# Two state-space scans: the first block-diagonal operand multiplied out on chip, the first decays issued ahead of the first copies, and a second buffer for output rows

### Which function is being tuned?

```python
DI, N, DT_RANK, D_CONV = 1024, 16, 64, 4

def step(h, inp):                       # h: 4 x 1024 x 16, for each of 1024 tokens
    dt_t, B_t, C_t, u_t = inp
    dA = jnp.exp(dt_t[:, :, None] * A)
    h = h * dA + (dt_t * u_t)[:, :, None] * B_t[:, None, :]
    y = jnp.einsum('bdn,bn->bd', h, C_t)
    return (h, y)
_, ys = jax.lax.scan(step, h0, seq)
y = jnp.transpose(ys, (1, 0, 2)) + u * D_param
y = y * jax.nn.silu(z)
y = jnp.einsum('bsd,ed->bse', y, out_proj_w)
# layer 2:  x + gate[:, None, :] * y
# layer 3:  x + gate[:, None, :] * y[:, inv_perm]
```

### What was edited?

The first `Bd` of each scan stage is no longer cleared and filled by small transfers. One transfer brings the raw B values of the first half (128 x 256 values) into a part of the tile `o`. VectorE makes a mask of 128 x 32 from the identity with two small additions, and `spread` writes the whole buffer as values times mask, in eight pieces of 128 x 1024 elements, each counted, so that TensorE's first eight products wait for one piece each. VectorE then clears the second `Bd`, which is filled by transfers as before. ScalarE's first decay is issued ahead of its first four copies. SyncE no longer waits at the start. In the layer-3 scan the idle tile `x` is the second buffer for output rows, and each of the two buffers has its own count of stores; layer 2 keeps one buffer.

```diff
@@ -1798,10 +1798,16 @@
                                                   "y_full", "gated", "A_in")}
         s.update({"o_" + n: core.count("out_" + n) for n in ("turned", "copied", "made", "gated")})
         s.update({"last_" + n: core.count("last_" + n) for n in ("turned", "copied")})
+        raw_in = core.stage_stored[6]
+        raw, diag, pairs = o[:, 0:NC * NS], o[:, NC * NS:NC * NS + TC], o[:, NC * NS + TC:NC * NS + 3 * TC]
+        SPREAD = 8
         crep_in = core.slot_in[0:4]
         bd_in, dt_in, dT_in = core.input_in[0:2], core.input_in[2:4], core.slot_in[4:6]
         z_in, uD_in, og_in, x_in, gt_in = core.stage_full[0:5]
-        g_out, o_out, Wo_in = core.stage_stored[0], core.stage_stored[1], core.consts_in
+        g_out, Wo_in = core.stage_stored[0], core.consts_in
+        rows_o = [o] if residual is not None else [o, x]
+        o_out = [core.stage_stored[1], core.stage_stored[7]][:len(rows_o)]
+        o_of = lambda n: rows_o[n % len(rows_o)]
         w = lambda eng, n, value: eng.wait_ge(s[n].handle, s[n].at(value))
         BLOCKS, HALF_UNITS = B * 2 * IB, IB * UNITS
         UNITS_ALL, TILES = BLOCKS * UNITS, B * TT
@@ -1823,6 +1829,8 @@
         def _(sp):
             def load_B(half, rows):
                 b, th = half // 2, half % 2
+                if half == 1:
+                    w(sp, "cleared", SPREAD + 1)
                 for t in rows:
                     sp.dma_start(Bd[th][t::TC, :, t, :],
                                  scr["Bcol"][b, th, :, t].rearrange("j c (k n) -> j (c k) n", n=NS)).then_inc(bd_in[th].handle, 16)
@@ -1893,7 +1901,8 @@
 
             def store_o(n):
                 w(sp, "o_gated", n + 1)
-                sp.dma_start(dst[n // TT, n % TT * P:(n % TT + 1) * P, :], o[:]).then_inc(o_out.handle, 16)
+                sp.dma_start(dst[n // TT, n % TT * P:(n % TT + 1) * P, :], o_of(n)[:]
+                             ).then_inc(o_out[n % len(o_out)].handle, 16)
 
             def load_kept(b):
 
@@ -1907,19 +1916,17 @@
                     sp.dma_start(kept_of(b, part), kept[b, part * HALF:(part + 1) * HALF, :].rearrange("(k p) d -> p k d", p=P)
                                  ).then_inc(kept_in[b % 3].handle, 16)
 
+            sp.dma_start(raw, scr["Bcol"][0, 0].rearrange("j t c e -> (j t) (c e)")).then_inc(raw_in.handle, 16)
             sp.dma_start(A[:], scr["A"][layer - 2].rearrange("i p e -> p i e")).then_inc(s["A_in"].handle, 16)
             load_dt(0)
             if permuted is not None:
                 sp.dma_start(idx[:], perm).then_inc(s["A_in"].handle, 16)
             load_dT(0)
             load_C(0, 0)
-            w(sp, "cleared", 1)
-            load_B(0, range(0, TC, 2))
             for q in range(1, 4):
                 load_C(0, q)
             load_dT(1)
             load_dt(1)
-            w(sp, "cleared", 2)
             for blk in range(BLOCKS + IB + 2):
                 half, m = blk // IB + 1, blk % IB
                 tile = (blk - IB - 1) // 2
@@ -2010,8 +2019,10 @@
                 j = blk % 2
                 if n % 8 == 0:
                     pe.wait_ge(dT_in[j].handle, dT_in[j].at(64 * (blk // 2 + 1)))
-                    if m == 0:
-                        pe.wait_ge(bd_in[th].handle, bd_in[th].at(16 * TC * (b + 1)))
+                    if m == 0 and b + th >= 1:
+                        pe.wait_ge(bd_in[th].handle, bd_in[th].at(16 * TC * (b + th)))
+                if n < SPREAD:
+                    w(pe, "cleared", n + 1)
                 if n >= 1:
                     w(pe, "laid", n)
                 for c in range(4):
@@ -2144,10 +2155,6 @@
                     first = group % 2 * GS
                     nc.scalar.copy(carry[:, m, first:first + GS], h[group % 3][:, :, HALF - 1]).then_inc(s["carried"].handle, 1)
 
-            w(act, "cleared", 1)
-            for t in range(1, TC, 2):
-                act.dma_start(Bd[0][t::TC, :, t, :],
-                              scr["Bcol"][0, 0, :, t].rearrange("j c (k n) -> j (c k) n", n=NS)).then_inc(bd_in[0].handle, 16)
             act.wait_ge(s["A_in"].handle, s["A_in"].at(16 if permuted is None else 32))
             def decay(k):
                 blk, p = k // UNITS, k % UNITS
@@ -2177,10 +2184,11 @@
                     dst_, src_ = gTl[:, :, IB - 1, :], turn_bank[0]
                 nc.scalar.copy(dst_, src_).then_inc(s["last_copied"].handle, 1)
 
+            decay(0)
             for n in range(4):
                 lay(n)
             for k in range(LOOP):
-                if k < UNITS_ALL:
+                if 1 <= k < UNITS_ALL:
                     decay(k)
                 if k + 4 < UNITS_ALL:
                     lay(k + 4)
@@ -2211,16 +2219,17 @@
                 w(dve, "o_made", n + 1)
                 if n % TT == 0:
                     dve.wait_ge(gt_in.handle, gt_in.at(16 * (n // TT + 1)))
-                if n >= 1:
-                    dve.wait_ge(o_out.handle, o_out.at(16 * n))
+                if n >= len(o_out):
+                    stores = o_out[n % len(o_out)]
+                    dve.wait_ge(stores.handle, stores.at(16 * (n // len(o_out))))
                 made = O[:] if n < REST else late[n - REST]
                 if residual is None:
-                    nc.vector.tensor_tensor(o[:], made, gt[:], ALU.mult).then_inc(s["o_gated"].handle, 1)
+                    nc.vector.tensor_tensor(o_of(n)[:], made, gt[:], ALU.mult).then_inc(s["o_gated"].handle, 1)
                 else:
                     nc.vector.tensor_tensor(made, made, gt[:], ALU.mult).then_inc(core.vector_step.handle, 1)
                     dve.wait_ge(core.vector_step.handle, core.vector_step.at(n + 1))
                     dve.wait_ge(x_in.handle, x_in.at(16 * (n + 1)))
-                    nc.vector.tensor_tensor(o[:], made, x[:], ALU.add).then_inc(s["o_gated"].handle, 1)
+                    nc.vector.tensor_tensor(o_of(n)[:], made, x[:], ALU.add).then_inc(s["o_gated"].handle, 1)
 
             def recur(k):
                 blk, p = k // UNITS, k % UNITS
@@ -2235,10 +2244,27 @@
                     nc.vector.tensor_tensor_scan(of, a[(2 * k + i) % 3][:], of, first, ALU.mult, ALU.add
                                                  ).then_inc(s["scanned"].handle, 1)
 
-            for k in range(2):
-                zeros = zero_eps[:, 1:2].broadcast_to([P, NC * TC * NS])
-                nc.vector.tensor_copy(Bd[k][:].rearrange("p c t n -> p (c t n)").bitcast(F32R), zeros
-                                      ).then_inc(s["cleared"].handle, 1)
+            def spread(n):
+
+                tt, first = n % 4, n // 4 * GS
+                values = raw.rearrange("p (a o n) -> p a o n", o=1, n=NS)[:, tt::4, :, first:first + GS]
+                places = diag.rearrange("p (o t q) -> p o t q", o=1, q=1)
+                shape = [P, NC // 4, TC, GS]
+                nc.vector.tensor_tensor(Bd[0][:, tt::4, :, first:first + GS].bitcast(F32R), values.broadcast_to(shape),
+                                        places.broadcast_to(shape), ALU.mult).then_inc(s["cleared"].handle, 1)
+
+            nc.vector.tensor_tensor(pairs, ident[:, 0:2 * TC], ident[:, 2 * TC:4 * TC], ALU.add
+                                    ).then_inc(core.scalar_step.handle, 1)
+            dve.wait_ge(core.scalar_step.handle, core.scalar_step.at(1))
+            nc.vector.tensor_tensor(diag, pairs[:, 0:TC], pairs[:, TC:2 * TC], ALU.add
+                                    ).then_inc(core.scalar_step.handle, 1)
+            dve.wait_ge(core.scalar_step.handle, core.scalar_step.at(2))
+            dve.wait_ge(raw_in.handle, raw_in.at(16))
+            for n in range(SPREAD):
+                spread(n)
+            zeros = zero_eps[:, 1:2].broadcast_to([P, NC * TC * NS])
+            nc.vector.tensor_copy(Bd[1][:].rearrange("p c t n -> p (c t n)").bitcast(F32R), zeros
+                                  ).then_inc(s["cleared"].handle, 1)
             if permuted is not None:
                 dve.wait_ge(s["A_in"].handle, s["A_in"].at(32))
                 for b in range(B):
```

More of the change, by code:

```diff
@@ L1968, in _ @@
             sp.wait_ge(g_out.handle, g_out.at(16 * LAST))
-            sp.wait_ge(o_out.handle, o_out.at(16 * TILES))
+            for stores in o_out:
+                sp.wait_ge(stores.handle, stores.at(16 * TILES // len(o_out)))
         @block.gpsimd
@@ L1990, in _ @@
                 for b in range(B):
-                    pool.wait_ge(o_out.handle, o_out.at(16 * TT * (b + 1)))
+                    for stores in o_out:
+                        pool.wait_ge(stores.handle, stores.at(16 * TT * (b + 1) // len(o_out)))
                     if b >= 2:
@@ L2283, in scan @@
     s["carried"].stage_added(UNITS_ALL // 8)
-    s["cleared"].stage_added(2)
+    s["cleared"].stage_added(SPREAD + 1)
+    core.scalar_step.stage_added(2)
+    raw_in.stage_added(16)
     s["A_in"].stage_added(16)
     for k in range(2):
-        bd_in[k].stage_added(16 * TC * B)
+        bd_in[k].stage_added(16 * TC * (B - 1 + k))
```

(4 more changed lines are left out.)

### What does the profiler show before the change?

The page is one execution under the profiler, slowest core; times in us unless marked ns, Lnnn a source line. Parts: engine busy times, 40 slices in busy tenths (PEclk is TensorE's granted clock), DMA queues, the critical chain, the costliest instruction groups (busy, mean ns, idle before and its releaser), DMA issues. The chain is left out here.

```text
span 6281.9 us, 85971 instructions
## 1 busy us (share of the span) xinstructions
PE 5507.6 (88%) x30568; PEld 3521.0 (56%) x30568; DVE 4683.8 (75%) x5712; ACT 4204.6 (67%) x6218; POOL 2479.7 (39%) x1098
## 2 busy tenths in 40 slices
PE   8989999998899989996788888888999678888886
PEld 3446666664455534443666666653444466666664
DVE  3349999996555545555999999984554699999996
ACT  2238888884232235556989898973555699999994
POOL 0000000000000000002999999971000499999997
PEclk9999999999999999997999999998999899999999
DMA  6453343323311033335656566633443655656566
GB/s 235 181 143 78 82 88 82 85 52 132 116 44 51 27 119 148 147 137 178 163 155 163 155 164 155 165 86 108 150 150 136 198 146 156 156 154 160 156 157 209
DMA packets 571257, 842.72 MB, mean 134 GB/s; under 512 B 100672, under 2 KB 240064, under 8 KB 570832
## 3 DMA queue, kind: packets, MB, share of 16 engines
q1 hardware_dynamic: 559312, 811.92, 44.3%
q0 software_dynamic: 5120, 16.78, 0.8%
q10 hardware_dynamic: 6400, 8.52, 0.4%
HBM read 544.23 MB, written 292.81 MB: 133 GB/s over the span
## 5 line engine op out<-in xcount | busy, mean ns | idle before, releaser
L1982 POOL TENSOR_TENSOR scan_hC<-scan_h,scan_Crep 128x1024 f32<-128x1024 f32 x1024 | 2395.4, 2372 | 2396.9 <-DVE scan_h L2235 2363.6
L2161 ACT ACTIVATE scan_a<-scan_dt,scan_A 128x512 f32<-128x512 f32 x2048 | 1368.4, 697 | 89.2 <-DVE scan_h L2235 71.8
L2031 PE MATMUL scan_y<-ident,scan_hC 128*128 128x128 f32 x8192 | 1115.2, 280 | 301.4 <-POOL scan_hC L1982 296.1
L2031 PEld LDWEIGHTS scan_y<-ident,scan_hC 128*128 128x128 f32 x8192 | 906.5, 142 | 687.0 <-POOL scan_hC L1982 638.7
L2235 DVE TENSOR_TENSOR_SCAN scan_h<-scan_a,scan_carry,scan_h 128x512 f32<-128x512 f32 x1024 | 1216.9, 1260 | 22.2 <-ACT scan_a L2161 19.4
L2235 DVE TENSOR_TENSOR_SCAN scan_h<-scan_a,scan_h 128x512 f32<-128x512 f32 x1024 | 1155.7, 1200 | 60.9 <-ACT scan_a L2161 60.3
L2137 ACT COPY scan_h<-scan_drive 128x1024 f32<-128x1024 f32 x1024 | 1041.7, 1017 | 179.9 <-PE scan_drive L2019 166.7
L2019 PE MATMUL scan_drive<-scan_Bd,scan_dT 128*128 128x256 f32 x4096 | 751.7, 306 | 134.8 <-ACT scan_h L2137 78.6
L2019 PEld LDWEIGHTS scan_drive<-scan_Bd,scan_dT 128*128 128x128 f32 x4096 | 559.6, 193 | 187.7 <-issue 101.3
L861 DVE CUSTOM_DVE_ANT_0 att_sm<-att_S,att_mneg 128x1024 f32<-128x1024 f32 x512 | 621.8, 1215 | 16.0 <-POOL att_mneg L787 15.8
L919 ACT ACTIVATE att_pr<-att_sm,att_nmax 128x1024 f32<-128x1024 f32 x512 | 590.5, 1153 | 57.9 <-DVE att_nmax L861 45.0
(11 more groups left out here) (189 smaller groups left out, 6173.9 us busy)
## 6 DMA issues: line engine op xcount, KB each, us to landing
scan_dT<-scratch_dtuT SPq DMA_DIRECT2D x512, 256.0 KB, 6.4
scratch_dtuT<-ssmin_dT SPq DMA_DIRECT2D x128, 512.0 KB, 3.3
scan_Crep<-scratch_bc SPq DMA_DIRECT2D x64, 1024.0 KB, 9.5
att_q<-scratch_q_split SPq DMA_DIRECT2D x256, 128.0 KB, 4.5
att_k<-scratch_k_split SPq DMA_DIRECT2D x256, 128.0 KB, 4.7
scratch_uD<-ssmin_uD SPq DMA_DIRECT2D x64, 512.0 KB, 3.4
scratch_z<-ssmin_zt SPq DMA_DIRECT2D x128, 256.0 KB, 2.3
scratch_dt<-ssmin_dt SPq DMA_DIRECT2D x64, 512.0 KB, 2.6
```

What stands on the lines that cost most here:

```text
L1982: nc.gpsimd.tensor_tensor(hC[k % 2][:], of, Crep[:, 2 * p:2 * p + 2, :], ALU.mult).then_inc(s["scaled"].handle, 1)
L2031: last = nc.tensor.matmul(y[j][:, t, :], hC[k % 2][:, i, t * P:(t + 1) * P], ident[:], start=(p == 0 and i == 0 and t == 0), stop=False, i ...
L2161: nc.scalar.activation(a[(2 * k + i) % 3][:], dt[j][:], ACT.Exp, scale=A[:, m, 2 * p + i:2 * p + i + 1]).then_inc(s["decayed"].handle, 1)
```

### What were the times without the change?

| What | us |
|---|---|
| Median of 3 runs (lowest, highest) | 6273.09 (6269.48, 6273.27) |
| The profiled execution's own time | 6283.99 |
| Its span | 6281.9 |
| DVE busy in the span | 4683.8 |
| ACT busy | 4204.6 |
| PE busy | 5507.6 |
| POOL busy, all of it in the later layers | 2479.7 |

### What was predicted before the run?

GpSimd's products by C were taken to set the scan stages' pace, with B transfers delaying each start. Two starts, 25 us, plus tail, 3 us, gave 28 us: 6273 - 28 = 6245 us, 8 in 10 between 6237 and 6255.

### Faster or slower?

The kernel needs nearly the same time, 0.31% less.

The changed kernel takes 6254.82 us in the median of 8 runs (6250.26 to 6260.48), against 6274.0 us (6269.48 to 6291.45, 8 runs) for the kernel before: 19.2 us less. The ratio is 0.9969, with a 95% interval from 0.996 to 0.9978, or 13.8 to 25.1 us. The forecast was 6245 us with a range from 6237 to 6255, so the time lies at the range's upper end, 0.2 us inside it, and the gain is two thirds of the 28 us forecast. In the two later sets of runs that the experiments are compared with, the kernel before had medians of 6270.69 us (28 runs) and 6270.84 us (12 runs), 15.9 and 16.0 us above the changed kernel's median. The profiled execution took 6259.84 us, with a span of 6258.0 us.

A forecast was written before the change was run, and what follows sets the result against it.

The forecast's parts named there:

- the term of 12.5 us: Start of each scan stage: first recurrence near 2922.5 instead of 2935.06, a gain of 12.5 us, 25 us for both.
- GpSimd sets the pace: Scan stages: GpSimd's products by C, 2.37 us for each of 512 units, so moving the first recurrence moves the stage.
- B's transfers held TensorE back: Stage start: TensorE idles 28.04 us until the B transfers have landed, starting 19.0 us after the stage's start.
- TensorE starts about 8.3 us after it: Stage start: dt*u transfers take 6.4 us each, landing near 2912 to 2914; first product near 2913, about 10.5 us earlier.
- the recurrence follows the first product by 9.4 us: Stage start: with the decays done during the wait, the first recurrence comes 9.4 us behind the first product, not 11.4.
- the 2 us that the early decays bring: Stage start: decays done in the wait cut the first recurrence's distance behind the first product from 11.4 to 9.4 us.
- the mask products and TensorE's path come out nearly level: Stage start: VectorE, free near 2922, and the path over TensorE, recurrence near 2922.5, nearly tie; neither can give much more.
- the bound of 11: Stage start, VectorE: mask products cost at most 2 x 0.69 us a piece, 11 us for eight.
- The fear that broadcast operands run four times slower: Mask product takes 44 us for eight, recurrence 20 us later in both stages, time about 6310 us; slower: chance 0.02.
- the tail gives 3 us: Layer-3 scan's end: two buffers remove the first gate's store wait, the last waits for one store; about 3 us gained.

### Why the gain came out at 19 us and not at 28

The main cause of the gain is that TensorE's first products of each scan stage no longer wait for the buffer `Bd` to be cleared and then filled by 32 small-piece transfers of B; VectorE builds it from one load instead. They start 10.1 and 9.7 us after the stage's start instead of 19.0 and 18.3. With that part alone on the kernel before, GpSimd's 65th multiply, a point behind the start's small gaps, came 9.3 and 8.5 us earlier in the two stages, and the kernel took 6258.29 us instead of 6270.69; with all parts the multiply came 10.0 and 9.6 us earlier. The parts in the changed kernel add up to 19.6 us at the two starts and 2.9 us in the tail, 22.5 us, against 19.2 us measured (13.8 to 25.1).

That the time of 6254.82 us fell inside the forecast range, whose upper end was 6255, is luck: the margin is 0.2 us, where runs of the changed kernel lie 10 us apart. The mechanism was right; the term of 12.5 us for each of the two starts was too large.

Step by step:

- That GpSimd sets the pace, and that an earlier first recurrence moves the stage: right for the most part. A lead of 10.8 us at the first recurrence was still 10.0 us after 64 units in the first stage, and 10.6 was 9.6 in the second. How it fares to the stage's end shows best with the seven later loads of C left out of both kernels, which takes GpSimd's waits for them away: in the second stage a lead of 9.7 us at the 65th multiply was still 9.5 us at the last, and in the first 10.6 us had become 3.9 us.
- That B's transfers held TensorE back: right. With B built on chip TensorE waited for the transfer of dt\*u instead.
- That dt\*u lands 7.3 to 9.3 us after the stage's start, and TensorE starts about 8.3 us after it: too early, and this is the main term that was mis-sized. It started at 10.1 us, so it gained 8.9 us in the first stage where 10.5 were forecast, and the first recurrence 10.8 us where 12.5 were. About 1 us of that lies in the forecast itself: TensorE waits for all four transfers of dt\*u, so its start belonged at the end of the forecast's own landing times, 9.3 us, and not in their middle. For the rest, the typical time of one such transfer in a running stage, 6.4 us, had been taken for it, where TensorE started 7.2 us after the issue of the last. At the start raw B, A and dt lie ahead of it in the same queue, and the transfer engines were full while they moved only 204 to 245 GB/s. When dt\*u was issued ahead of A and dt, TensorE started at 7.7 us. The Trainium skill's page "DMA: Bandwidth & Descriptors", section "Queues, rings and completion order", says that each transfer engine takes descriptors in the order of its ring. The traces agree: with dt\*u issued first TensorE started at 7.7 us and ScalarE, which needs dt, at 8.8 us; with dt first it was 10.1 and 4.8 us.
- That the recurrence follows the first product by 9.4 us with the decays done in the wait: right, 9.46 us (2908.98 to 2918.44).
- That the 2 us that the early decays bring at the first recurrence stay: wrong in part. The second unit's decays now stand behind a copy on ScalarE, VectorE waited 0.71 us for them and GpSimd 0.62 us for VectorE. With the early decays alone on the kernel before, the first recurrence came 2.2 us earlier and the 65th multiply only 1.6 and 1.5 us. In the changed kernel they are worth 0.7 and 1.1 us on top of the B build.
- That the mask products and TensorE's path come out nearly level: wrong, but at no cost. The eight products took 9.17 us, not the bound of 11, and VectorE stood idle for 4.05 us before the first recurrence. The fear that broadcast operands run four times slower did not come true: 1.22 us a piece of 1024 elements. The Trainium skill's page "VectorE: DVE Perf Modes", section "The TRN2 errata — SBUF-src ops pay a fixed extra latency per instruction", gives (N + 151) / 0.96 ns for a 32-bit two-operand addition, measured there at 512 and 2048 elements; for 1024 that is 1.224 us by estimate. The trace agrees with 1.218 us for these multiplications.
- That the tail gives 3 us: right, 2.9 us. The first of the two waits for a store went, and the last gate waits for one 6.43 us. With the second buffer alone the tail took 70.0 us instead of 74.6.

So the sum should have been about 22.5 and not 28: 2 x 9.8 instead of 2 x 12.5 at the starts. The further 3 us down to the measured 19.2 lie inside the interval. Three other comparisons point the same way, though two of them share the runs of the kernel before and each difference is about as large as the noise: against the same points of their traces the whole time gained 5.6 us less with the new build of B alone (12.4 instead of 18.0), 4 us less with dt\*u issued first (18.3 instead of 22.2), and 4.9 us less with the later loads of C left out of both kernels (18.0 instead of 22.9). The last of these also says that no gain of 28 us was made and then given back at the later loads of C.

By the traces the place to look for this difference is the first scan's later part. From the 65th to the last multiply it took 1110 to 1135 us in eight kernels, longest in the changed one, where GpSimd waited 22.9 us for C against 11.7 us in the kernel before. With the later loads of C left out it was 1117.1 us in the changed and 1110.4 us in the unchanged kernel. There GpSimd waited 10.4 us instead of 5.6 us for TensorE's turning, mostly at places where TensorE's granted clock had fallen to its lower level of 1.2 GHz, eight times against three. One profile of each cannot tell whether the change itself brings these falls and waits or whether they are scatter, and this stays open.

### What carries over to other kernels?

When a stage's first work waits for one transfer, list everything that the same work needs and what lies ahead of it in the queue: once the slow item is gone, the next one in the queue is the bound, and its time at a crowded start is not its typical time in the running stage. Swapping two transfers that are both needed only moves the wait from one engine to the other. For gains of a few microseconds in a kernel whose runs scatter by ten, compare fixed points of the traces (first product, 65th unit, tail) and not whole times alone, and then follow the lead to the stage's end: here it held in the second scan and not in the first. When an engine waits for a load that is made of several transfers, cost the last of them.

### What was not expected of the hardware?

- Full transfer engines moved 204 to 245 GB/s while dt\*u and what was ahead of it came in, and 388 GB/s two microseconds later with the C rows. From 2903 on nearly all packets were of 2 KB in both stretches, so small packets are not the reason, which stays open; busy transfer engines say little on how soon a given load lands.
- Taking the seven later C reloads of each scan away gave 10.5 us (6.9 to 20.7 by the interval), while the waits for them had added up to 21.4 us in the kernel before's profile, an execution some 10 us longer than the median. What it clearly took away was scatter: the nine runs then lay 7.7 us apart, where the twelve of the kernel before lay 26.5.
- The middle of a scan, with the same instructions, took between 1110 and 1135 us in the first stage and between 1089 and 1099 us in the second, from one profiled execution to another (the two kernels without the C reloads left out).
- Two traces side by side at the same unit show what goes with a short fall of TensorE's granted clock: in a stretch of 20 us with 0.91 instead of 1.00, GpSimd, which waits there for TensorE's turning, fell 1.4 us behind.
